# Summing the four bilinear corners inside the TensorE transposes of a deformable convolution's last layer

## The chip, the cores and the metric

One core of one Trainium2 chip runs the whole program in one launch. The metric is the device time in microseconds of one execution; lower is better. The kernel before was timed three times.

## The reference

The input is x, float32, 16 images of 64 channels by 56 x 56 pixels. Four layers follow, each adding its result to x after a group normalisation: an attention over all pixels, a deformable convolution, a diagonal LSTM, and a second, adaptive deformable convolution. The change is in the last one. There, small convolutions give every pixel nine sampling positions and a mask; each position takes a bilinear mean of four neighbouring pixels, and a 3 x 3 convolution with stride 3 runs over the sampled values:

```python
x_off = g_lt[:, None] * gather(q_lt_x, q_lt_y) + g_rb[:, None] * gather(q_rb_x, q_rb_y) \
      + g_lb[:, None] * gather(q_lt_x, q_rb_y) + g_rt[:, None] * gather(q_rb_x, q_lt_y)
mm = (m * ad_m).transpose(0, 2, 3, 1)[:, None]
x_off = x_off * mm
...
return conv2d(x_off, w_conv, None, ks, 0)
```

For one pixel and one of the nine taps this is a sum of four corners, each of 64 channels, each times its own weight.

## The kernel before, in words

All tensors are float32. Images go in 8 pairs (two images fill the 128 partitions as 2 x 64 channels). The pixels of an image go in 7 chunks of 448 (NCH = 7); a chunk of a pair is 896 pixels, that is 7 tiles of 128 pixels (TPC = 7). So the last layer has 8 x 7 x 7 = 392 tiles. Its tiles and semaphores bear the prefix d_; the first sampled layer, b_, is built by the same function `sampled_layer` (line 131) with `att` set, since it interleaves the attention with the sampling.

A table in DRAM holds, for every pixel, the 64 channels of that pixel and of its three neighbours: one row of 256 floats holds all four corners. A tile goes through five engines:

- GpSimd (line 405, `body`): a memset of a one-column tile and a wait on it drain the queue (lines 414, 415); then a wait until the buffer is free (line 416, `samples_ready`); then nine indirect DMAs (line 420), one per tap, each of which fetches 128 rows into GB, the tile `gathered`. GB has G_BUFS = 4 buffers; tile t of a chunk uses buffer t % 4. Since 7 is no multiple of 4, tiles 0 to 2 of a chunk use the buffer that was used three tiles before, tile 3 one from seven tiles before, and tiles 4 to 6 one from four tiles before (BACK, line 233).
- VectorE: `weigh_corners` (line 877) multiplies the 128 x 2304 values in place by the weights W4, which lie in PSUM; `add_columns` (line 885) adds the halves of the corners, 128 x 1152 values, in place; `add_rows` (line 890) adds what is left into the tile S (`sample`, two buffers of 128 x 576) and so frees the buffer of GB.
- TensorE: `turn_samples` (line 531) transposes S in five pieces, four of 128 x 128 and one of 128 x 64, into PSUM banks 5 and 7, which hold one tile at a time.
- ScalarE: `evict_samples` (line 695) copies these to the tile ST (`sampleT`, lines 699 and 700).
- TensorE, after the seventh tile: `apply_taps` (line 542) multiplies by the taps' weights, ten matmuls of 448 columns, onto 64 partitions for each image; VectorE adds the result to x (`finish_sampling`, line 908) and SP stores it.

Each engine's order is written out by hand. On TensorE a chunk begins, after a wait for the result of the chunk before, with the convolution that gives the next chunk's offsets (`offsets`, line 430, nine matmuls) and its transposes (`turn_offsets`, line 437); the seven turns follow, with four transposes for the next pair's table behind the third and the fifth (`turn_rows`, line 449), and then the taps. On VectorE a chunk is a list of 21 steps (`chunk`, line 940): step 3t multiplies tile t, step 3t + 1 and 3t + 2 add; the positions of the next chunk are computed in `place`, `split` and `index_rows` (lines 781, 818, 829) ahead of steps 6, 8 and 10. A chunk ends with `finish_sampling`, and the next begins with `corner_weights` (line 847), which writes W4.

At a change of pair, VectorE and TensorE first normalise the pair after it (`normalize_for_sampling`, line 756): x is loaded into the buffer of the pair that has just been finished, the LSTM's two results h are added (lines 766 and 769), statistics are taken, and the normalised image is written; TensorE waits for that in `prepare_norm` (line 445). There are seven such changes, at the starts of pairs 0 to 6.

Of the kernel before, what the change touches and what calls it, by code (L numbers as in the profile page):

```python
# [25 lines left out]
P = 128  # L26
C = 64
# [7 lines left out]
TAPS = 9  # L35
TPC = 2 * CH // P
# [11 lines left out]
G_BUFS = 4  # L48
# [7 lines left out]
def wait_apart(eng, sem, value):  # L56

    eng.wait_ge(sem, value)  # L58
    eng.nop(nofuse=True)  # L59
# [71 lines left out]
def sampled_layer(nc, sem, PS, K, tag, x, xin, hs, out, tables, groups, taps, adaptive, pairs, att=None, xs=None):  # L131
# [17 lines left out]
    with ExitStack() as ctx:  # L149
        def sb(name, shape, dt=F32):  # L150
            return ctx.enter_context(nc.sbuf_tensor(tag + name, shape, dt))
# [10 lines left out]
        GB = sb("gathered", [P, G_BUFS, TAPS, 4 * C])  # L162
# [1 line left out]
        OW = sb("ow", [P, TAPS, C])  # L164
        OB = sb("ob", [C, 1])
        WK = sb("wk", [P, 5, C])
        S = sb("sample", [P, 2, TAPS * C])
        DRAIN = sb("drain", [P, 1])
        OM = sb("om", [C, C + CH + C])
        OMT = sb("omT", [P, TPC, 32])  # L170
# [13 lines left out]
        weighed = sm("weighed"); corners_ready = sm("corners_ready")  # L184
        gathered = [sm(f"gathered{n}") for n in range(G_BUFS)]
        samples_ready = sm("samples_ready"); samplesT_mm = sm("samplesT_mm"); samplesT_ready = sm("samplesT_ready")
# [40 lines left out]
        RG = TJ // 2  # L227
        OWN = 35 if adaptive else 10
        ZEROED = 3 + NB + (1 if att else 0)
        OWN_ATT = Norm.OWN + 2 * NCH  # L230
        W_DMAS = 4 * len(groups) + 2 + (4 if att else 0)

# [146 lines left out]
        @block.gpsimd  # L379
        def _(pool):  # L380
            pool.memset(OW[:, :, :], 0.0).then_inc(zeroed, 1)  # L381
            pool.memset(OB[:, :], 0.0).then_inc(zeroed, 1)
            pool.memset(OM[:, :], 0.0).then_inc(zeroed, 1)

            pool.sem_inc(g_ready, 1)
            pool.sem_inc(y_ready, 1)
            pool.sem_inc(y_stored, 1)
            pool.sem_inc(samples_ready, TPC)
            pool.sem_inc(samplesT_mm, 2)
            pool.sem_inc(samplesT_ready, 1)  # L390
            pool.sem_inc(conv_done, 1)
            pool.sem_inc(coords_ready, 1)
            pool.sem_inc(omT_mm, 1)
            pool.sem_inc(weighed, 1)
            if att:
                pool.sem_inc(skg_ready, 1)
                pool.sem_inc(right_ready, 1)
                pool.sem_inc(left_stored, 1)
                pool.sem_inc(right_stored, 1)
                pool.memset(WV[:, :], 0.0).then_inc(zeroed, 1)  # L400
                pool.sem_inc(relu_done, 1)
                pool.sem_inc(sum_done, A_BUFS)
                pool.sem_inc(xin_ready, 1)

            def body(i, m, b, q, nxt):
                if m is None:
                    return
                wait_apart(pool, table_written, m + 1)
                for j in range(NCH):
                    c = m * NCH + j  # L410
                    wait_apart(pool, coords_ready, q + j + 1)
                    for t in range(TPC):
                        g = t % G_BUFS
                        pool.memset(DRAIN[:, :], 0.0).then_inc(pool_drained, 1)  # L414
                        wait_apart(pool, pool_drained, c * TPC + t + 1)
                        wait_apart(pool, samples_ready, c * TPC + t + 1 - BACK[t] + TPC)
                        for k in range(TAPS):
                            n = (j * TPC + t) * TAPS + k
                            ix = IU[b][:, n:n + 1]
                            pool.indirect_dma_start(GB[:, g, k, :], None, tables[b],  # L420
                                                    bass.IndirectOffsetOnAxis(ap=ix, axis=0)).then_inc(gathered[g], 16)

            rounds(pool, lambda m, b, q: None, body)

        @block.tensor
        def _(pe):
# [104 lines left out]
            def turn_samples(c, t, q):  # L531
                if t == 0:
                    pe.wait_ge(omT_ready, q + 1)
                pe.wait_ge(samples_ready, c * TPC + t + 1 + TPC)
                pe.wait_ge(samplesT_ready, c * TPC + t + 1)
                for s in range(5):
                    n = P if s < 4 else C
                    mm = pe.transpose(PS[0:n, 5 + 2 * (s // 4), (s % 4) * P:(s % 4 + 1) * P],  # L538
                                      S[:, t % 2, s * P:s * P + n], K.ident[:, :])
                mm.then_inc(samplesT_mm, 1)  # L540

            def apply_taps(c):
# [66 lines left out]
        def _(act):  # L609
# [85 lines left out]
            def evict_samples(c, t):  # L695
                if t == 0:
                    act.wait_ge(conv_done, c + 1)
                act.wait_ge(samplesT_mm, c * TPC + t + 3)
                act.activation(ST[:, 0:4, t * P:(t + 1) * P], PS[:, 5, :].rearrange("p (s f) -> p s f", s=4), ACT.Copy)  # L699
                act.activation(ST[0:C, 4, t * P:(t + 1) * P], PS[0:C, 7, 0:P], ACT.Copy).then_inc(samplesT_ready, 1)  # L700

# [49 lines left out]
        def _(v):  # L751
# [95 lines left out]
            def corner_weights(c, q):  # L847

                v.wait_ge(coords_ready, q + 2)
                flat = "p t k -> p (t k)"  # L850
                for n, (yw, xw) in enumerate(((LO, WL), (HI, WL), (LO, WH), (HI, WH))):
                    ins = v.tensor_tensor(W4[:, :, n], yw[:, 0].rearrange(flat), xw[:, :, :].rearrange(flat), ALU.mult)
                ins.then_inc(corners_ready, 1)
                v.wait_ge(corners_ready, c + 1)
# [69 lines left out]
            def body(i, m, b, q, nxt):  # L924
# [15 lines left out]
                def chunk(j, last):  # L940
                    for k in range(3 * TPC):
                        if m is not None:
                            c, t = m * NCH + j, k // 3
                            if k == 3 * (TPC - 1) and att and i is None:
                                skew_pair(j)
                            if k == 0:
                                corner_weights(c, q + j - 1)
                            to = (j + 1, b) if not last else (0, nxt[1]) if nxt else None
                            if to and k == 6:
                                own = Count(q + j, OWN)  # L950
                                place(q + j, to[0], own)
                            if to and k == 8:
                                split(own)
                            if to and k == 10:
                                index_rows(*to, own)
                            if k % 3 == 0:
                                weigh_corners(c, t)
                            elif k % 3 == 1:
                                add_columns(c, t)
                            else:  # L960
                                add_rows(c, t)
                    if i is not None:
                        finish_attention(i * NCH + j, j)
                    if m is not None:
                        finish_sampling(m * NCH + j, j, b)
# [386 lines left out]
```

## Time and profile before

| | |
|---|---|
| median of 3 runs | 13,330.09 us (13,321.09 to 13,341.04) |
| the profiled execution | 13,316.38 us |
| its span, first to last instruction | 13,314.6 us |
| busy share: TensorE matmul, VectorE, ScalarE, GpSimd | 58%, 46%, 41%, 56% |
| indirect transfers of the last layer on GpSimd | 3528, 3743.9 us busy, 1061 ns each |
| mean granted clock of TensorE | 0.751 |

The attention and the first sampled layer take the first part of the span, the LSTM the part from some 5.5 to 8.1 ms, and the last layer the rest, from some 8.2 ms on. In the rows below, an idle time after a bar or in square brackets is the time that the engine stood still ahead of the instruction, and the arrow names what ended it; "issue" means that nothing in the profile did. The granted clock is a share of 2.4 GHz: 1.00 is 2.4 GHz and 0.50 is 1.2 GHz, its two levels.

### The profile page before, as it was taken

The page shows a single profiled execution, that of the slowest core. Times are in us where ns is not written, and L with a number is a line of the kernel's source. Part 1 is how long each engine was busy: PE and PEld are TensorE (multiplying, and loading weights), DVE is VectorE, ACT ScalarE, POOL GpSimd, SP SyncE. Part 2 cuts the span into 40 slices and gives each one's busy share as a digit, 9 for nine tenths or more (in the row PEclk, how much of TensorE's full clock was granted, in tenths as well). Part 3 has the DMA queues.
Part 4 walks back from the last instruction along what each step waited for, and adds up shares of the span by engine and source line. Part 5 has one row for each costly group of instructions (what it writes and reads, how often), then busy time and mean ns, then how long its engine had stood idle before and what let it go on. Part 6 is the DMA issues. An engine that isn't in the chain of part 4 may idle for free. (4 is left out here: it accounts for less than half of the span.)

```text
span 13314.6 us, 107699 instructions
## 1 busy us (share of the span) xinstructions
PE 7733.9 (58%) x26294; PEld 3101.8 (23%) x26294; DVE 6167.8 (46%) x8183; ACT 5428.7 (41%) x8343; POOL 7494.9 (56%) x7857
## 2 busy tenths in 40 slices
PE   7887878787787878433888883333332332332332
PEld 2222222222222222111444441111111111111111
DVE  2445454444545454453444443454544454545444
ACT  6655646565565556312888882111111111111100
POOL 0375757576675757573000002777777777777776
PEclk9888889888888888666999996565565665665665
DMA  0232323233333323475222226343434343433332
GB/s 8 65 99 91 99 92 99 92 98 94 98 96 93 99 91 98 123 183 126 57 57 56 58 55 123 101 120 101 121 100 121 101 121 100 121 101 102 101 96 90
DMA packets 1169070, 1280.20 MB, mean 96 GB/s; under 512 B 795966, under 2 KB 924414, under 8 KB 1164670
## 3 DMA queue, kind: packets, MB, share of 16 engines
q0 software_dynamic: 338688, 925.30, 23.3%
q1 hardware_dynamic: 815710, 347.84, 11.3%
q10 hardware_dynamic: 14368, 3.21, 0.1%
q8 instruction: 167, 2.74, 0.1%
q14 instruction: 137, 1.12, 0.0%
HBM read 1080.00 MB, written 195.82 MB: 96 GB/s over the span
## 5 line engine op out<-in xcount | busy, mean ns | idle before, releaser
L420 POOL DMA_INDIRECT d_gathered<-table,d_iu x3528 | 3743.9, 1061 | 1301.8 <-issue 969.7
L420 POOL DMA_INDIRECT b_gathered<-table,b_iu x3528 | 3639.4, 1032 | 1305.8 <-issue 973.6
L538 PE MATMUL PS<-ident,d_sample 128*128 128x128 f32 (+1 forms) x1960 | 497.2, 416 | 3134.1 <-DVE d_sample L895 2983.4
L883 DVE TENSOR_TENSOR b_gathered<-b_gathered,PS 128x2304 f32<-128x2304 f32 x392 | 1000.9, 2553 | 1653.2 <-DMA b_gathered<-table,b_iu 1643.1
L883 DVE TENSOR_TENSOR d_gathered<-d_gathered,PS 128x2304 f32<-128x2304 f32 x392 | 1001.0, 2554 | 1629.1 <-DMA d_gathered<-table,d_iu 1619.3
L516 PE MATMUL PS<-b_key 64*128 64x448 f32 (+1 forms) x5600 | 1569.9, 642 | 8.9 <-ACT b_values L684 6.4
L699 ACT ACTIVATE d_sampleT<-PS 128x512 f32<-128x512 f32 x392 | 233.1, 595 | 3247.2 <-PE PS L538 3247.2
L690 ACT ACTIVATE b_weights<-PS 128x896 f32<-128x896 f32 (+1 forms) x1400 | 1269.3, 907 | 668.7 <-PE PS L516 667.2
L526 PE MATMUL PS<-b_weights,b_values 128*64 128x448 f32 (+1 forms) x5600 | 1445.7, 601 | 9.9 <-ACT b_weights L693 9.7
L693 ACT ACTIVATE b_weights<-b_weights 128x896 f32<-128x896 f32 (+1 forms) x1400 | 1330.4, 950 | 44.6
L1174 ACT ACTIVATE l_gates<-PS,l_gate_bias 64x448 f32<-64x448 f32 x1792 | 1125.6, 628 | 31.1 <-PE PS L1151 2.3
L538 PEld LDWEIGHTS PS<-ident,d_sample 128*128 128x128 f32 (+1 forms) x1960 | 327.8, 201 | 3281.6 <-issue 3042.7
L1150 PE MATMUL PS<-l_x_and_h,l_gate_weights 128*128 128x448 f32 x1792 | 900.3, 586 | 230.7 <-ACT l_gates L1174 219.6
L381 POOL MEMSET d_ow<- 128x576 f32 x1 | 0.6, 578 | 1831.1 <-POOLq L1045 1831.1
L538 PE MATMUL PS<-ident,b_sample 128*128 128x128 f32 (+1 forms) x1960 | 397.1, 349 | 1064.7 <-DVE b_sample L895 1057.0
L1151 PE MATMUL PS<-l_x_and_h,l_gate_weights 128*128 128x448 f32 x1792 | 872.9, 570 | 0.0
L414 POOL MEMSET b_drain<- 128x1 f32 x392 | 46.0, 117 | 1111.3 <-SPq L59 1044.7
L516 PEld LDWEIGHTS PS<-b_key 64*128 64x128 f32 (+1 forms) x5600 | 462.4, 199 | 850.0 <-issue 850.0
L699 ACT ACTIVATE b_sampleT<-PS 128x512 f32<-128x512 f32 x392 | 231.0, 589 | 1015.8 <-PE PS L538 1015.8
L548 PE MATMUL PS<-d_sampleT,d_wk 128*64 128x448 f32 (+1 forms) x1120 | 585.5, 676 | 47.1 <-ACT d_sampleT L700 47.1
L538 PEld LDWEIGHTS PS<-ident,b_sample 128*128 128x128 f32 (+1 forms) x1960 | 259.6, 167 | 1334.4 <-issue 1332.9
L526 PEld LDWEIGHTS PS<-b_weights,b_values 128*64 128x64 f32 (+1 forms) x5600 | 299.8, 143 | 1053.7 <-issue 1053.7
(222 smaller groups left out, 9609.4 us busy)
## 6 DMA issues: line engine op xcount, KB each, us to landing
b_gathered<-table,b_iu POOLq DMA_INDIRECT x3528
d_gathered<-table,d_iu POOLq DMA_INDIRECT x3528, 2.8
l_x_and_h<-xs SPq DMA_DIRECT2D x224, 224.0 KB, 3.6
hs<-l_hT SPq DMA_DIRECT2D x224, 224.0 KB, 2.4
d_h<-hs SPq DMA_DIRECT2D x32, 1554.0 KB, 28.0
table<-b_table_rows SPq DMA_DIRECT2D x208, 128.0 KB, 1.9
table<-d_table_rows SPq DMA_DIRECT2D x208, 128.0 KB, 2.4
xs<-b_key SPq DMA_DIRECT2D x14, 1568.0 KB, 17.8
```

The source lines that it names most:

```text
L420: pool.indirect_dma_start(GB[:, g, k, :], None, tables[b], bass.IndirectOffsetOnAxis(ap=ix, axis=0)).then_inc(gathered[g], 16)
L516: mm = pe.matmul(PS[0:keys(k), 2 * (k % S_BUFS) + a, 0:CH], KEY[r, 0, k * P:k * P + keys(k)], KEY[r, 0, j * CH:(j + 1) * CH], start=True, ...
L526: mm = pe.matmul(PS[a * C:(a + 1) * C, 4, 0:CH], VT[0:n, k, a * C:(a + 1) * C], AW[0:n, k % A_BUFS, a, :], start=(k == 0), stop=(k == QT - 1),
L538: mm = pe.transpose(PS[0:n, 5 + 2 * (s // 4), (s % 4) * P:(s % 4 + 1) * P], S[:, t % 2, s * P:s * P + n], K.ident[:, :])
L548: mm = pe.matmul(PS[a * C:(a + 1) * C, 7, 0:CH], WK[0:n, s, :], ST[0:n, s, a * CH:(a + 1) * CH], start=(s == 0), stop=(s == 4), skip_group ...
L690: act.activation(AW[0:n, k % A_BUFS], PS[0:n, 2 * (k % S_BUFS):2 * (k % S_BUFS) + 2, 0:CH], ACT.Relu).then_inc(relu_done, 1)
L693: act.activation(AW[0:n, k % A_BUFS], AW[0:n, k % A_BUFS], ACT.Square).then_inc(squared, 1)
L699: act.activation(ST[:, 0:4, t * P:(t + 1) * P], PS[:, 5, :].rearrange("p (s f) -> p s f", s=4), ACT.Copy)
L883: v.tensor_tensor(g4, g4, w4, ALU.mult).then_inc(weighed, 1)
L1150: pe.matmul(o, A[:, d, p, 0, :], R[:, b, d, lo:lo + HALF], start=True, stop=False)
L1151: pe.matmul(o, A[:, d, p, 1, :], R[:, b, d, lo + 1:lo + 1 + HALF], start=False, stop=True)\
L1174: ins = act.activation(GS[ROW[d], half, g, :], PS[r, q, 0:HALF], ACT.Tanh if g == 2 else ACT.Sigmoid, bias=GBIAS[r, g:g + 1])
```

## The change

In the last layer alone, the two sums on VectorE are left out, and the tile S with them. TensorE takes the weighted corners from GB themselves: for each of nine taps it multiplies four blocks of 128 pixels by 64 channels by the identity matrix and lets them add up in PSUM, so that one chain of four matmuls both sums the corners and turns them. That is 36 matmuls of 64 by 128 where there were five transposes. Two taps share a piece of 128 partitions in PSUM; the inner loop alternates between its two halves. GpSimd's wait for a free buffer is now on `samplesT_mm`, which TensorE raises after a turn, and TensorE's is on `weighed`, which VectorE raises after a multiply. VectorE waits for its own last multiply before it writes new corner weights.

```diff
--- before.py
+++ after.py
@@ -164,7 +164,7 @@
         OW = sb("ow", [P, TAPS, C])
         OB = sb("ob", [C, 1])
         WK = sb("wk", [P, 5, C])
-        S = sb("sample", [P, 2, TAPS * C])
+        S = sb("sample", [P, 2, TAPS * C]) if att else None
         DRAIN = sb("drain", [P, 1])
         OM = sb("om", [C, C + CH + C])
         OMT = sb("omT", [P, TPC, 32])
@@ -227,6 +227,7 @@
         RG = TJ // 2
         OWN = 35 if adaptive else 10
         ZEROED = 3 + NB + (1 if att else 0)
+        TURNED = 2 if att else TPC
         OWN_ATT = Norm.OWN + 2 * NCH
         W_DMAS = 4 * len(groups) + 2 + (4 if att else 0)
 
@@ -386,7 +387,7 @@
             pool.sem_inc(y_ready, 1)
             pool.sem_inc(y_stored, 1)
             pool.sem_inc(samples_ready, TPC)
-            pool.sem_inc(samplesT_mm, 2)
+            pool.sem_inc(samplesT_mm, TURNED)
             pool.sem_inc(samplesT_ready, 1)
             pool.sem_inc(conv_done, 1)
             pool.sem_inc(coords_ready, 1)
@@ -413,7 +414,10 @@
                         g = t % G_BUFS
                         pool.memset(DRAIN[:, :], 0.0).then_inc(pool_drained, 1)
                         wait_apart(pool, pool_drained, c * TPC + t + 1)
-                        wait_apart(pool, samples_ready, c * TPC + t + 1 - BACK[t] + TPC)
+                        if att:
+                            wait_apart(pool, samples_ready, c * TPC + t + 1 - BACK[t] + TPC)
+                        else:
+                            wait_apart(pool, samplesT_mm, c * TPC + t + 1 - BACK[t] + TURNED)
                         for k in range(TAPS):
                             n = (j * TPC + t) * TAPS + k
                             ix = IU[b][:, n:n + 1]
@@ -531,12 +535,22 @@
             def turn_samples(c, t, q):
                 if t == 0:
                     pe.wait_ge(omT_ready, q + 1)
-                pe.wait_ge(samples_ready, c * TPC + t + 1 + TPC)
+                if att:
+                    pe.wait_ge(samples_ready, c * TPC + t + 1 + TPC)
+                else:
+                    pe.wait_ge(weighed, c * TPC + t + 2)
                 pe.wait_ge(samplesT_ready, c * TPC + t + 1)
                 for s in range(5):
                     n = P if s < 4 else C
-                    mm = pe.transpose(PS[0:n, 5 + 2 * (s // 4), (s % 4) * P:(s % 4 + 1) * P],
-                                      S[:, t % 2, s * P:s * P + n], K.ident[:, :])
+                    if att:
+                        mm = pe.transpose(PS[0:n, 5 + 2 * (s // 4), (s % 4) * P:(s % 4 + 1) * P],
+                                          S[:, t % 2, s * P:s * P + n], K.ident[:, :])
+                        continue
+                    for r in range(4):
+                        for e in range(n // C):
+                            mm = pe.matmul(PS[e * C:(e + 1) * C, 5 + 2 * (s // 4), (s % 4) * P:(s % 4 + 1) * P],
+                                           GB[:, t % G_BUFS, 2 * s + e, r * C:(r + 1) * C], K.ident[:, :],
+                                           start=(r == 0), stop=(r == 3), skip_group_check=True)
                 mm.then_inc(samplesT_mm, 1)
 
             def apply_taps(c):
@@ -695,7 +709,7 @@
             def evict_samples(c, t):
                 if t == 0:
                     act.wait_ge(conv_done, c + 1)
-                act.wait_ge(samplesT_mm, c * TPC + t + 3)
+                act.wait_ge(samplesT_mm, c * TPC + t + 1 + TURNED)
                 act.activation(ST[:, 0:4, t * P:(t + 1) * P], PS[:, 5, :].rearrange("p (s f) -> p s f", s=4), ACT.Copy)
                 act.activation(ST[0:C, 4, t * P:(t + 1) * P], PS[0:C, 7, 0:P], ACT.Copy).then_inc(samplesT_ready, 1)
 
@@ -847,6 +861,8 @@
             def corner_weights(c, q):
 
                 v.wait_ge(coords_ready, q + 2)
+                if not att:
+                    v.wait_ge(weighed, c * TPC + 1)
                 flat = "p t k -> p (t k)"
                 for n, (yw, xw) in enumerate(((LO, WL), (HI, WL), (LO, WH), (HI, WH))):
                     ins = v.tensor_tensor(W4[:, :, n], yw[:, 0].rearrange(flat), xw[:, :, :].rearrange(flat), ALU.mult)
@@ -955,6 +971,8 @@
                                 index_rows(*to, own)
                             if k % 3 == 0:
                                 weigh_corners(c, t)
+                            elif not att:
+                                continue
                             elif k % 3 == 1:
                                 add_columns(c, t)
                             else:
```

## Rows read from the trace of the kernel before

**Rows 1.** The chain that ended last, by engine.

```profile
POOL 28%; issue 10%; DVE 0%; DMA 0%; SPq 0%; POOLq 0%; PE 0%; ACT 0%; ACTq 0%; DVEq 0%
```

**Rows 2.** Groups by line, then line 420's ns min/median/max.

```profile
L420 POOL DMA_INDIRECT d_gathered<-table,d_iu x352 | 365.9, 1040 | 130.6 <-issue 97.8 <-POOL d_drain L414 32.8
...
L420 POOL DMA_INDIRECT d_gathered<-table,d_iu x3333: 940/946/6716, 8399.8 to 13199.8; - x197
```

**Rows 3.** Timeline of one tile: start us, us, engine, line.

```profile
9804.58 1.32 PE L538 MATMUL PS<-ident,d_sample 128*128 128x128 f32 x5 [12.27 <-DVE d_sample L895]
...
9806.43 0.26 ACT L700 ACTIVATE d_sampleT<-PS 64x128 f32<-64x128 f32 x1
...
9811.15 2.55 DVE L883 TENSOR_TENSOR d_gathered<-d_gathered,PS 128x2304 f32<-128x2304 f32 x1 [6.70 <-DMA d_gathered<-table,d_iu]
...
9812.52 0.94 POOL L420 DMA_INDIRECT d_gathered<-table,d_iu  x1 [0.30 <-issue]
...
9814.40 1.35 DVE L888 TENSOR_TENSOR d_gathered<-d_gathered 128x1152 f32<-128x1152 f32 x1
9815.02 1.54 POOL L420 DMA_INDIRECT d_gathered<-table,d_iu  x1 [0.30 <-issue]
9815.87 0.76 DVE L895 TENSOR_TENSOR d_sample<-d_gathered 128x576 f32<-128x576 f32 x1
```

**Rows 4.** Timeline of GpSimd at a change of pair.

```profile
9478.02 0.12 POOL L414 MEMSET d_drain<- 128x1 f32 x1
...
9482.82 1.71 POOL L420 DMA_INDIRECT d_gathered<-table,d_iu  x1 [0.30 <-issue]
...
9490.78 0.12 POOL L414 MEMSET d_drain<- 128x1 f32 x1
...
9533.57 1.86 POOL L420 DMA_INDIRECT d_gathered<-table,d_iu  x1 [0.30 <-issue]
...
9538.24 1.93 POOL L420 DMA_INDIRECT d_gathered<-table,d_iu  x1 [0.30 <-issue]
9540.17 0.11 POOL L414 MEMSET d_drain<- 128x1 f32 x1
```

**Rows 5.** Timeline of the other engines there.

```profile
9479.77 2.55 DVE L883 TENSOR_TENSOR d_gathered<-d_gathered,PS 128x2304 f32<-128x2304 f32 x1 [7.94 <-DMA d_gathered<-table,d_iu]
...
9484.73 1.33 PE L538 MATMUL PS<-ident,d_sample 128*128 128x128 f32 x5 [11.44 <-DVE d_sample L895]
...
9486.90 10.90 PE L548 MATMUL PS<-d_sampleT,d_wk 128*64 128x448 f32 x20 [0.84 <-ACT d_sampleT L700]
...
9530.47 8.42 PE L434 MATMUL PS<-d_gp,d_ow 128*64 x18 [3.50 <-DVE d_gp L774]
...
9541.43 0.76 PE L538 MATMUL PS<-ident,d_sample 128*128 128x128 f32 x5 [1.06 <-ACT d_omT L625]
```

**Rows 6.** Timeline of TensorE, from one chunk to the next.

```profile
9764.60 1.32 PE L538 MATMUL PS<-ident,d_sample 128*128 128x128 f32 x5 [11.55 <-DVE d_sample L895]
...
9788.13 0.76 PE L538 MATMUL PS<-ident,d_sample 128*128 128x128 f32 x5 [1.06 <-ACT d_omT L625]
```

**Rows 7.** TensorE bursts; then ns min/median/max of line 548.

```profile
3010.91 0.97 PE L526 MATMUL PS<-b_weights,b_values 128*64 128x448 f32 x4
...
9766.76 5.49 PE L548 MATMUL PS<-d_sampleT,d_wk 128*64 128x448 f32 x7 [0.84 <-ACT d_sampleT L700]
...
9773.56 2.85 PE L548 MATMUL PS<-d_sampleT,d_wk 128*64 128x448 f32 x7
...
L548 PEld LDWEIGHTS PS<-d_sampleT,d_wk x1060: 129/137/232, 8401.9 to 13132.4; 128*64 128x64 f32 x142, 64*64 64x64 f32 x35
L548 PE MATMUL PS<-d_sampleT,d_wk x1060: 536/540/1010, 8401.9 to 13132.8; 128*64 128x448 f32 x142, 64*64 64x448 f32 x35
```

**Rows 8.** Windows: busy us of PE, PEld, DVE, ACT, POOL; granted clock, DMA.

```profile
9534.00:9543.00 9.00, 6.33 (x27) 2.56 (x24) 6.38 (x8) 3.16 (x9) 6.88 (x7) 1.00 1.20 198
9544.00:9594.00 50.00, 14.35 (x45) 8.59 (x46) 30.61 (x48) 7.23 (x17) 37.20 (x39) 0.50 0.96 183
```

## The prediction, made before the result was known

> **What bounds the kernel now.** I read the chain that ended last first: 28% of the span is GpSimd at the indirect transfers of line 420 of the last layer, and another 10% is "issue", the engine's own pause between two of them; no other engine has 1% [rows 1]. So in the last layer GpSimd sets the pace and the other four engines run beside it. The groups say the same from inside: in a stretch with no change of image pair, all 130.6 us of GpSimd's idle time ahead of these transfers come from its own issue and its own drain memset, none from another engine's semaphore [rows 2]. It never waits for a buffer.
>
> A transfer's mean is 1040 ns there, its median 946 [rows 2]. The timeline of one tile shows where the 94 ns come from. A transfer takes 0.94 us while VectorE multiplies corners by weights (line 883, one operand in PSUM). The one that runs into the two sums (lines 888 and 895, both operands in SBUF) takes 1.54, and it ends at 9816.56, with the second sum, which began 0.1 us after the first ended, done by 9816.63 [rows 3]. So the sums, off the critical path by their own 2.1 us, lengthen the engine that is on it.
>
> **The change, part by part.** *Sums removed.* 392 tiles lose 1.35 + 0.76 us of VectorE each [rows 3], which beside GpSimd is worth nothing by itself. What counts is the stretch: 3528 transfers × (1.040 − 0.946) us = 331.6 us [rows 2]. The stretch of a transfer under the h additions at a change of pair is not in that mean and stays. A tile costs GpSimd 12.76 us with one transfer of 1.71 in it [rows 4]; with that one at 0.95 it is 12.0. A chunk of seven tiles goes from 7 × (12.0 + 9 × 0.094) = 89.9 to 84.0 us.
>
> *Matrix work added.* Five transposes become 36 matmuls of 128 columns by 64 per tile. A float32 matmul is two records in this trace (ten matmuls of line 548 are 20 records), so 72. At the high clock seven records of 448 columns take 2.85 us, a step of (2.85 − 0.54)/6 = 0.385; at the low clock 5.49, a step of (5.49 − 1.01)/6 = 0.747 [rows 7]. By columns (128/448) a step is 0.110 or 0.213 us. Whether the two column halves run side by side is the unknown. The nearest row is line 526 of the first layer, where two adjacent matmuls go to the same two halves: four records take 0.97 us, where one after the other they would need 3 × 0.385 + 0.54 = 1.70 [rows 7]. They run in pairs. So a tile is 32 pair steps and 8 single ones: 40 steps, 4.6 us high and 8.8 us low with the last one's tail. If nothing ran in pairs it would be 72 steps, 8.1 or 15.6 us. I take pairs, since that row has the same halves and the same order.
>
> *Which clock.* Today a tile's 1.3 us burst runs low; the last taps burst stayed low for its first 5.5 us and then rose [rows 7]. A turn that starts low and does the same takes 5.5 + (8.8 − 5.5)/2 = 7.2 us. I use 7.2, with 4.6 and 8.8 as its ends.
>
> *Does it fit beside GpSimd?* On TensorE a chunk is 22.2 us from the last turn's end to the next chunk's first turn (taps, offsets and the waits between) [rows 6], two groups of four transposes for the table (2 × 1.1 by the 1.32 of five), six hand-overs while ScalarE empties the one PSUM bank (0.8 from a turn's end to the copy's end [rows 3], 1.0 with the signals), and seven turns: 30.3 + 7 × 7.2 = 80.7 us, under 84.0. It fits, with little room: from 7.7 us a turn it would not.
>
> *The buffer is freed later.* GpSimd's wait moves from the sum to the turn, and behind it stand the nine transfers of a tile and everything after. Inside a chunk a turn ends 1.75 + 2.55 + 7.2 = 11.5 us after its gather (1.75 from the gather's end to the multiply [rows 4, 5]), and its buffer is wanted 3 × 12.0 = 36 us after it, 24 across a chunk's end. The first turn of a chunk starts 22.2 us after the last one's end, so 34 us after the last gather, and ends by 34 + 7.2 = 41; its buffer is wanted at 4 × 12.0 = 48. No wait.
>
> At a change of pair there is one. The last gather ends at 9478.02 and the fifth tile of the new pair wants the first tile's buffer at 9540.17 [rows 4]. Today the sums free it in time. In the new kernel the first turn must, and that stands behind the taps, the write, the load and normalisation of the next images, the offsets convolution and its transposes: it starts at 9541.43 [rows 5]. Ahead of it the old pair's last turn starts 2.3 us sooner (9482.4, behind the multiply, for 9484.73) but lasts 7.2 for 1.3, and the 20 tap records after it, already at the high clock, take 20 × 0.385 = 7.7 for 10.9 [rows 5]: together + 0.4. With everything low it is + 5.2. The turn itself comes just as the clock falls (1.00 up to 9543, 0.50 from 9544 [rows 8]), so 4.6 to 8.8 us; I take 6.7. It ends at 9541.8 + 6.7 = 9548.5. GpSimd, whose stretched transfers of 1.71, 1.86 and 1.93 lose 2.7 us, wants it at 9537.5. New wait: 11 us (9 to 18), at seven changes of pair: 77 us (62 to 125).
>
> *Edits at no cost.* The new wait of the corner weights on `weighed` is for VectorE's own last multiply, and VectorE has just waited for the taps, far later. ScalarE's copies and SP's issues are unchanged. At the very end of the kernel the longer turn is paid back by the faster taps (the same + 0.4).
>
> **Sum**, against the profiled execution's own 13,316.4 us: − 331.6 + 77 = 13,062. The three runs' median is 13.7 us above that execution; added, **13,076**. With the bounds of the wait, 13,061 to 13,124.
>
> **A rule against it.** The spacing of line 548's records equals their columns, with the next weight load (0.137 us) inside it [rows 7]: loads are hidden. The Trainium skill, "TensorE: Matmul & The Clock Gate", Part 3 (The mechanism), says that a weight load overlaps running matmuls only when the row group differs, and here every load spans all rows. By that rule no load would be hidden; that is rival C. This trace disagrees with it.
>
> **The rivals.** *A, all of the gain and no wait* (the buffers cover the change of pair, since the chain ahead of the first turn shortens): 13,330 − 332 = 12,998. For it, the wait is only 11 us; against it, each link of the chain is in the rows.
>
> *B, TensorE becomes the bound, slower.* Its place is the chunk's cycle, 30.3 + 7 × turn. From 7.7 us a turn it eats the gain, from 8.5 (89.9 us a chunk, as now) the kernel gets slower. With every turn at the low clock, 8.8: 91.9 us, 2.0 × 56 chunks = + 112: 13,442. Without pairs at the low clock it would be far worse. For it, the clock is low in most of today's chunk [rows 8]; against it, dense bursts raise it [rows 7] and a TensorE that has become the bound is dense. In between, at 8.2 a turn, part of the gain is left: 87.7 a chunk, − 2.2 × 56 = 13,207.
>
> *C, weight loads not hidden:* 72 × (0.110 + 0.137) = 17.8 us a turn, 154.9 a chunk, + 65 × 56 = 3,640: 16,970. Against it, rows 7.
>
> *D, it doesn't free GpSimd:* if the stretch came with any VectorE work, and not the sums, it stays, and only the waits are added: 13,330 + 77 = 13,407. Against it, the 0.94 under the multiply [rows 3].
>
> **How the numbers follow.** Forecast 0.76, A 0.08, part of the gain 0.05, B 0.07, C 0.01, D 0.03. A measurement of this kernel can tell some 0.2% (27 us) from no change. Faster: forecast, A and most of the partial case, 0.87; same, the rest of it, 0.02; slower, B, C and D, 0.11. The range reaches down to A with a little for the runs' scatter, 12,990, and up through the forecast's own bounds to the partial case, 13,210; some 1.1 in 10 is left out.
>
> **What would show it.** Right: the transfer's mean in mid-pair near 0.95 us; the matrix records of the turn in pairs, a turn of 4.6 to 8.8 us and a granted clock above the 0.50 that the middle of a chunk has today [rows 8]; GpSimd waiting for the turn some 9 to 18 us at each of seven changes of pair, and nowhere else; a chunk of 84 us in between. Wrong: GpSimd waiting for TensorE at every chunk (B), transfers still stretched (D), no wait at the changes of pair (A).

## The result, and the profile after

Median of eight runs 13,078.98 us (13,056.08 to 13,085.13), against 13,322.92 (13,309.68 to 13,341.04) in eight runs of the kernel before: a ratio of 0.9815, 95% interval 0.9804 to 0.9825. The profiled execution took 13,073.25 us, its span 13,071.4; before, the span was 13,314.6. So 243.2 us of span have to be accounted for. Line 424 is now the transfers, 551 the turn, 562 the taps, 438 the offsets convolution and 899 the multiply.

First the chain that ended last, by engine. Of GpSimd's 28% [rows 1] five points are gone; TensorE, which had none, has 3%.

```profile
POOL 23%; issue 9%; PE 3%; DVE 2%; DMA 1%; SPq 1%; POOLq 0%; ACT 0%; ACTq 0%; DVEq 0%
```

Next the groups by line (busy us, mean ns | idle time ahead, and what ended it): the transfers over the whole run, and then in a stretch with no change of pair, the answer to [rows 2].

```profile
L424 POOL DMA_INDIRECT d_gathered<-table,d_iu x3528 | 3416.7, 968 | 1377.6 <-issue 967.2 <-POOL d_drain L415 318.1 <-PE PS L551 92.4
...
L424 POOL DMA_INDIRECT d_gathered<-table,d_iu x302 | 285.7, 946 | 111.5 <-issue 83.1 <-POOL d_drain L415 28.4
```

In mid-pair the mean has come down to 946 ns, the old median, so no transfer is stretched there any more, and no other engine stands among the releasers. Over the whole run one does: TensorE's turn. The waits of GpSimd (us in total, times, longest) show that those waits are few and long:

```profile
POOL d_gathered L424 <- PE PS L551: 92.4, 18, 15.0
```

Seven of the 18 stand at the fifth tile after a change of pair, and take 15.0, 11.6, 10.5, 11.2, 11.2, 11.0 and 11.6 us; the other eleven, though put down to the turn, are the pause of some 0.9 us that every tile has. One of the seven places, in the timeline (start us, us, engine, line), the counterpart of [rows 4] and [rows 5]:

```profile
9429.38 0.12 POOL L415 MEMSET d_drain<- 128x1 f32 x1
...
9433.80 6.74 PE L551 MATMUL PS<-ident,d_gathered 128*64 128x128 f32 x72 [6.04 <-DVE d_gathered L899]
...
9441.38 8.16 PE L562 MATMUL PS<-d_sampleT,d_wk 128*64 128x448 f32 x20 [0.84 <-ACT d_sampleT L714]
...
9461.06 5.95 DVE L780 TENSOR_TENSOR d_x<-d_x,d_h 128x3136 f32<-128x3136 f32 x1 [10.86 <-DMA d_x<-x]
9461.83 6.00 POOL L424 DMA_INDIRECT d_gathered<-table,d_iu  x1 [0.30 <-issue]
9467.03 5.83 DVE L783 TENSOR_TENSOR d_x<-d_x,d_h 128x3080 f32<-128x3080 f32 x1
9468.13 5.56 POOL L424 DMA_INDIRECT d_gathered<-table,d_iu  x1 [0.30 <-issue]
...
9479.15 1.92 DVE L788 TENSOR_SCALAR d_gp<-d_x,d_gn_group,d_gn_rstd 128x3136 f32<-128x3136 f32 x1
9479.65 2.23 POOL L424 DMA_INDIRECT d_gathered<-table,d_iu  x1 [0.30 <-issue]
...
9481.68 9.12 PE L438 MATMUL PS<-d_gp,d_ow 128*64 x18 [3.60 <-DVE d_gp L788]
...
9488.14 0.11 POOL L415 MEMSET d_drain<- 128x1 f32 x1
...
9493.35 4.58 PE L551 MATMUL PS<-ident,d_gathered 128*64 128x128 f32 x72 [1.06 <-ACT d_omT L639]
9498.70 0.99 POOL L424 DMA_INDIRECT d_gathered<-table,d_iu  x1 [10.45 <-PE PS L551]
```

The old pair's last gather ends at 9429.38. Four tiles later, at 9488.14, GpSimd is ready for the first tile's buffer. TensorE starts the turn that frees it at 9493.35, behind taps, the load of the next x, the h additions, normalisation and offsets, and GpSimd goes on at 9498.70. Two transfers of 6.00 and 5.56 us stand in between: they lie under the h additions, which the change left alone.

The turn itself is on TensorE's side of the trace. The first row is its group, the second its records by ns min/median/max; then the records that touch the first 0.42 us of one turn; then a turn after a wait and a turn close behind another.

```profile
L551 PE MATMUL PS<-ident,d_gathered 128*64 128x128 f32 x28224 | 2248.9, 319 | 1280.2 <-DVE d_gathered L899 1128.0
...
L551 PEld LDWEIGHTS PS<-ident,d_gathered x28224: 132/137/232, 8278.1 to 13058.9; 128*64 128x64 f32 x199
...
9647.58 0.66 PE L551 MATMUL PS<-ident,d_gathered 128*64 128x128 f32 x8 [1.06 <-ACT d_omT L639]
...
9621.87 6.25 PE L551 MATMUL PS<-ident,d_gathered 128*64 128x128 f32 x72 [4.54 <-DVE d_gathered L899]
...
9653.09 4.55 PE L551 MATMUL PS<-ident,d_gathered 128*64 128x128 f32 x72 [0.93 <-ACT d_sampleT L714]
```

2248.9 us over 392 tiles are 5.74 us a turn. Eight records start in 0.42 us, two in each step, and the steps behind the first are 0.109 us: they run in pairs, and 40 such steps and a tail make the 4.55 us of the fastest turn. A weight load takes 0.137 us and still fits into steps of 0.109, so loads are hidden.

The windows (busy us of PE, PEld, DVE, ACT, POOL; granted clock; DMA), over the same 50 us as the second line of [rows 8], which here begin 51 us behind the first turn and not 3, and then over a stretch as near to that turn as there:

```profile
9544.00:9594.00 50.00, 37.06 (x338) 25.54 (x336) 20.01 (x48) 7.89 (x19) 36.13 (x43) 0.90 0.36 109
...
9497.00:9547.00 50.00, 36.21 (x459) 32.14 (x457) 18.95 (x32) 7.68 (x17) 34.96 (x41) 0.90 0.91 174
```

In both the granted clock is 0.90 where it was 0.50, mostly the upper of the two levels (2.4 GHz) for the lower (1.2 GHz), with TensorE busy for 36 to 37 us of 50, for 14.35.

**The account.** Transfers 3743.9 to 3416.7 us: - 327.2. Idle time ahead of them 1301.8 to 1377.6: + 75.8. The layer's first gather begins 7.3 us later than before, 4 us of that ahead of the layer in code that is the same; after the last gather 0.9 us more. The sum is - 243.2, the whole difference of the spans.

### The profile page after: what moved, and what is told of

Its sections match the earlier page's. It is cut to its first block and busy times, and to the rows that moved or that the text cites. A ratio compares the mean times of both kernels' runs of the same rounds, so it can differ in the third digit from the quotient of the medians.

```text
span 13071.4 us, 158352 instructions
## 1 busy us (share of the span) xinstructions
PE 9332.5 (71%) x52558; PEld 4859.1 (37%) x52558; DVE 5350.1 (41%) x7399; ACT 5429.5 (42%) x8343; POOL 7171.9 (55%) x7857
## 5 line engine op out<-in xcount | busy, mean ns | idle before, releaser
L424 POOL DMA_INDIRECT d_gathered<-table,d_iu x3528 | 3416.7, 968 | 1377.6 <-issue 967.2
L551 PE MATMUL PS<-ident,d_gathered 128*64 128x128 f32 x28224 | 2248.9, 319 | 1280.2 <-DVE d_gathered L899 1128.0
L551 PEld LDWEIGHTS PS<-ident,d_gathered 128*64 128x64 f32 x28224 | 2157.8, 166 | 1365.8 <-DVE d_gathered L899 1212.4
L1168 PEld LDWEIGHTS PS<-l_x_and_h,l_gate_weights 128*128 128x128 f32 x1792 | 347.2, 203 | 591.8 <-ACT l_gates L1192 330.2
```

Of the source, the lines that this page charges most:

```text
L424: pool.indirect_dma_start(GB[:, g, k, :], None, tables[b], bass.IndirectOffsetOnAxis(ap=ix, axis=0)).then_inc(gathered[g], 16)
L551: mm = pe.matmul(PS[e * C:(e + 1) * C, 5 + 2 * (s // 4), (s % 4) * P:(s % 4 + 1) * P], GB[:, t % G_BUFS, 2 * s + e, r * C:(r + 1) * C], K. ...
L1168: pe.matmul(o, A[:, d, p, 0, :], R[:, b, d, lo:lo + HALF], start=True, stop=False)
```

## The experiments

The theory: what was gained is the stretch of transfers under two VectorE sums whose operands lie in SBUF, and what was lost is a wait at each change of pair, since a buffer is now freed by a turn behind a long chain. Rivals: the stretch comes with any VectorE work; the wait belongs to a bound TensorE; the turn fits only because of the order of its matmuls. All times stand beside the kernel before on the same chip (13,328 to 13,333 us).

**1. Seven buffers.** A tile then wants the buffer of the tile seven back, not four, so at a change of pair the first turn has three more tiles of time.

```diff
+    G_BUFS = 4 if att else 7
-        GP = [sb(f"gp{n}", [P, GPW]) for n in range(NB)]
+        GP = [sb(f"gp{n}", [P, GPW if att else 3392]) for n in range(NB)]
```

The second line only makes room for the buffers.

> The changed kernel with seven buffers instead of four in the last layer, one for each tile of a chunk (the padded images are cut to 3392 columns to make room). My theory: the seven waits of GpSimd at the changes of pair, 75.8 us above the usual 0.9 us, are for the buffer alone, so they go: about 13,003 us (12,995 to 13,015), no pause over 2 us between the drain memset and the first transfer of a tile. Rival: the wait only changes its name, since GpSimd then waits at the same place for positions or for the table, or TensorE's chain ends later anyway: within 15 us of the changed kernel, 13,065 to 13,090.

Measured: 12,992.83 us (12,981.47 to 12,993.81, five runs), ratio 0.9748 (0.9735 to 0.9761), 2 us below the expected range. The group of transfers, and GpSimd's waits for the turn:

```profile
L425 POOL DMA_INDIRECT d_gathered<-table,d_iu x3528 | 3414.9, 968 | 1287.0 <-issue 971.5 <-POOL d_drain L416 303.0 <-PE PS L552 12.5
...
POOL d_gathered L425 <- PE PS L552: 12.5, 15, 0.8
```

No wait is longer than 0.8 us, and the seven chunks with a change of pair take GpSimd 94 us for 106. TensorE's work is the same, so the waits were for a buffer. The gain is a little more than the 75.8 us of waits, as the idle time came out 14.8 us below even the kernel before: the usual pause ahead of a tile is 0.846 us for 0.884 on average. The trace shows where: with four buffers GpSimd's sequencer runs one more register instruction ahead of 252 of the 392 tiles, and their pause is 0.896 us in the median; ahead of the other 140, and of all tiles with seven buffers, it does not, and the pause is 0.834. 252 × 0.062 = 15.6 us. With seven buffers the count that a tile waits for is the same in the code as the one its drain has just waited for, so there is nothing to compute; that this is the reason is argued from the code alone.

**2. The first turn ahead of the offsets, four buffers.** TensorE and ScalarE do the first turn of a chunk and its copy before the next offsets, not behind them.

```diff
             def sampling_chunk(m, b, q, nxt, j, last):
+                if not att:
+                    pe.wait_ge(y_ready, m * NCH + j + 1)
+                    turn_samples(m * NCH + j, 0, None)
                 if nxt or not last:
...
-                for t in range(TPC):
+                for t in range(0 if att else 1, TPC):
```

> The changed kernel with the first turn of every chunk moved ahead of the offsets convolution on TensorE and its copy ahead of the offsets' on ScalarE; still four buffers. My theory: at a change of pair the first turn then stands behind the multiply (in the kernel before, 9530.7 + 2.6 = 9533.3) and no longer behind 8.4 us of convolution and 2.5 us of transposes and copies; it ends at 9538 to 9541 where GpSimd wants the buffer at 9537.5. The wait falls from 11 us to 0 to 3 us: 13,003 to 13,025 us. Rival: what delays the first turn is the multiply, not its place on TensorE, or the later offsets delay the positions of the next chunk: no gain, 13,079 us or more.

Measured: 13,059.68 us (13,048.89 to 13,067.01, five runs), ratio 0.9799 (0.9786 to 0.9813). This missed: some 35 us above the expected range. GpSimd at one change of pair, its fifth and sixth tile (the timeline, the rows that name the turn), and all waits for the turn:

```profile
9499.05 0.94 POOL L424 DMA_INDIRECT d_gathered<-table,d_iu  x1 [2.72 <-PE PS L551]
9514.08 1.01 POOL L424 DMA_INDIRECT d_gathered<-table,d_iu  x1 [3.97 <-PE PS L551]
...
POOL d_gathered L424 <- PE PS L551: 75.6, 31, 5.7
```

The wait at the fifth tile fell from 11 us to between 2.0 and 5.0, and another of 4.0 to 5.7 took its place at the sixth: that tile's buffer hangs on the second turn, which still stands behind the offsets. I had moved the one turn that GpSimd named and not asked which was late next. The chain was right, the cure was too short: a buffer helps every tile, an earlier turn one.

**3. The kernel before, with the sums' second operand taken from PSUM.** This leaves out the corners' sum: each sum adds a corner weight instead of the second corner. VectorE's instructions, sizes and waits stay.

```diff
-                v.tensor_tensor(gx[:, :, 0:P], gx[:, :, 0:P], gx[:, :, P:2 * P], ALU.add).then_inc(weighed, 1)
+                other = gx[:, :, P:2 * P] if att else W4[:, t * TAPS:(t + 1) * TAPS, 0:1].to_broadcast([P, TAPS, P])
+                v.tensor_tensor(gx[:, :, 0:P], gx[:, :, 0:P], other, ALU.add).then_inc(weighed, 1)
```

(and the same in the second sum)

> The kernel before, its two sums of the last layer kept in number, size and place, but with the second operand read from PSUM (the corner weights) instead of SBUF; what is summed is not the corners. My theory: only an instruction with both operands in SBUF lengthens a transfer, so the transfers of the last layer fall from 1061 to about 968 ns and, with no wait added, the time is 13,323 - 327 = 12,996 us (12,985 to 13,010). Rival (D of the prediction): any work on VectorE lengthens them: 13,323 us, 1061 ns.

Measured: 13,008.63 us (13,002.61 to 13,011.79, four runs), ratio 0.9761 (0.9746 to 0.9776). The timeline of one tile and the group of transfers:

```profile
9604.08 1.35 DVE L889 TENSOR_TENSOR d_gathered<-d_gathered,PS 128x1152 f32<-128x1152 f32 x1
9604.49 0.95 POOL L420 DMA_INDIRECT d_gathered<-table,d_iu  x1 [0.30 <-issue]
9605.56 0.76 DVE L897 TENSOR_TENSOR d_sample<-d_gathered,PS 128x576 f32<-128x576 f32 x1
9605.74 0.95 POOL L420 DMA_INDIRECT d_gathered<-table,d_iu  x1 [0.30 <-issue]
...
L420 POOL DMA_INDIRECT d_gathered<-table,d_iu x3528 | 3413.1, 967 | 1303.1 <-issue 969.6 <-POOL d_drain L414 325.9 <-DVE d_sample L897 7.6
```

The two VectorE instructions take their old 1.35 and 0.76 us [rows 3], but the transfer beside them takes 0.95 for 1.54. So it isn't VectorE work as such: it is the second operand in SBUF. And without the change's matrix work no wait at a change of pair is longer than 2.3 us. The Trainium skill says in "SBUF — State Buffer", section "SBUF: two separate sides", that a VectorE instruction with two SBUF inputs and a GpSimd instruction that reads SBUF exclude each other at a shared port pair: the one that starts first has it for its whole length. The traces agree in one direction: a transfer, which reads its indices from SBUF, takes 0.95 us with one SBUF operand beside it and 1.54 with two. The other direction doesn't show: in the kernel before, 262 of the 392 first sums began while a transfer ran, and they took 1.34 to 1.39 us, no more than the other 130 (1.36 to 1.42).

**4. The changed kernel, with two sums of the old sizes put back.** They add halves of the padded image into a scratch tile that nobody reads.

```diff
                             elif not att:
-                                continue
+                                n = P if k % 3 == 1 else C
+                                v.wait_ge(samples_ready, c * 2 * TPC + 2 * t + k % 3 - 1 + TPC)
+                                v.tensor_tensor(D[:, 0:TAPS * n], GP[b][:, 0:TAPS * n], GP[b][:, TAPS * n:2 * TAPS * n], ALU.add)\
+                                    .then_inc(samples_ready, 1)
```

> The changed kernel with two sums of the old sizes put back on VectorE at the old places, from the padded image into a scratch tile that nobody reads. My theory: two operands in SBUF are enough, whatever tile they lie in; the transfers rise from 968 to about 1060 ns, + 327 us, and since GpSimd comes later to the change of pair its seven waits shrink by some 2.7 us each: about 13,390 us (13,350 to 13,420). Rival: the stretch came from sums and transfers working on the same buffer: 13,079 us, 968 ns.

Measured: 13,355.70 us (13,341.88 to 13,364.65, ten runs), ratio 1.0019 (1.0010 to 1.0028). The group:

```profile
L425 POOL DMA_INDIRECT d_gathered<-table,d_iu x3528 | 3689.7, 1046 | 1376.3 <-issue 969.6 <-POOL d_drain L416 322.4 <-PE PS L552 84.2
```

276.7 us more than the changed kernel, of which 3689.7 - 3416.7 = 273.0 are the transfers'. The sums alone bring the stretch back, although they touch no buffer of the transfers. The mean is 1046, not the old 1061 over the whole run: nearly as many transfers begin under these sums (444 for 448), but on average 0.55 us into the first sum for 0.42, so less of it is left to hold them. With 3, the gain has its cause from both sides.

**5. Neighbouring matmuls to the same half.** The inner loops are exchanged, so that per two taps eight records go to the lower half of the PSUM partitions and then eight to the upper.

```diff
-                    for r in range(4):
-                        for e in range(n // C):
+                    for e in range(n // C):
+                        for r in range(4):
```

> The changed kernel with the two inner loops of the turn exchanged: the four corners of one tap, all into one half of PSUM's partitions, and then those of the next tap. Same matmuls, same sums, but neighbours no longer go to different halves. My theory: the halves ran side by side (40 steps of 0.109 us, 4.55 us a turn at the high clock) and now do so no more: 72 steps, 8.1 us at the high clock and up to 15.6 at the low one. A chunk on TensorE is 19.5 us between last and first turn, two table groups, six hand-overs of 0.9 and seven turns: 27.0 + 7 x 8.1 = 83.7 us, even with GpSimd's 83.6; the waits at the changes of pair grow by 3 to 5 us each. 13,100 to 13,350 us, TensorE waited for in every chunk where a turn starts low. Rival: the pairs were only an order of records and the turn is bound by issue: 4.6 to 7.5 us a turn, 13,079 us.

Measured: 13,081.60 us (13,076.77 to 13,085.95, four runs), ratio 0.9814 (0.9799 to 0.9829): the time of the changed kernel. One turn in the timeline, then the records that touch its first 0.42 us, and those that touch the 1.0 us behind that:

```profile
9508.88 5.00 PE L551 MATMUL PS<-ident,d_gathered 128*64 128x128 f32 x72 [0.93 <-ACT d_sampleT L714]
...
9508.88 0.62 PE L551 MATMUL PS<-ident,d_gathered 128*64 128x128 f32 x4 [0.93 <-ACT d_sampleT L714]
...
9509.12 1.37 PE L551 MATMUL PS<-ident,d_gathered 128*64 128x128 f32 x18
```

The theory's claim fell. At first the records come one by one, four in 0.42 us where the changed kernel had eight, and then 18 are seen in a stretch of 1.0 us, mostly two at a time. So TensorE starts the upper half's records beside the lower half's last four although they stand behind them; the trace doesn't name the halves, and this is read from the four single records and the order of the loop. A turn costs 5.00 us for 4.55 at best, 6.08 for 5.74 on average, and there is room for that.

**6. Experiment 1, with the h additions in seven pieces of eight image rows.** It is tried as a version, and tests whether a transfer is held by one VectorE instruction at a time.

```diff
-                    v.tensor_tensor(xv, xv, column_ap(HD[:, 0, :], 0, [[H + 1, H], [H, W]]), ALU.add).then_inc(own_add, 1)
+                    for h in range(0, H, 8):
+                        ins = v.tensor_tensor(xv[:, h:h + 8], xv[:, h:h + 8],
+                                              column_ap(HD[:, 0, :], h * (H + 1), [[H + 1, 8], [H, W]]), ALU.add)
+                    ins.then_inc(own_add, 1)
```

(and the same for the second addition)

> The kernel with seven buffers, and at a change of pair the two additions of h (5.9 us each, both operands in SBUF) cut into seven pieces of 8 image rows each, same sums. My theory: a transfer is held until the VectorE instruction that is running ends, so two transfers lose 10 us in all to two long ones; with pieces of 0.9 us some eight transfers lose 0.4 us each, 3 to 4 us a change: 6.5 us less at seven changes, 12,993 - 45 = 12,948 us (12,935 to 12,970). Rival: pieces that follow each other without a gap hold a transfer as one long instruction does: 12,993 us, two transfers of 5 to 7 us a change.

Measured: 12,944.23 us (12,942.06 to 12,951.80, five runs), ratio 0.9711 (0.9698 to 0.9724), the best of all. A change of pair in the timeline, and the group:

```profile
9427.16 6.35 DVE L782 TENSOR_TENSOR d_x<-d_x,d_h 128x448 f32<-128x448 f32 x7 [11.46 <-DMA d_x<-x]
9427.86 1.12 POOL L425 DMA_INDIRECT d_gathered<-table,d_iu  x1 [0.30 <-issue]
9429.28 1.48 POOL L425 DMA_INDIRECT d_gathered<-table,d_iu  x1 [0.30 <-issue]
9431.71 1.75 POOL L425 DMA_INDIRECT d_gathered<-table,d_iu  x1 [0.83 <-POOL d_drain L416]
9433.54 6.23 DVE L789 TENSOR_TENSOR d_x<-d_x,d_h 128x448 f32<-128x448 f32 x7
...
L425 POOL DMA_INDIRECT d_gathered<-table,d_iu x3528 | 3368.0, 955 | 1287.0 <-issue 970.3 <-POOL d_drain L416 304.7 <-PE PS L552 10.8
```

The additions became a little longer (6.35 + 6.23 us for 5.95 + 5.83), but transfers of 6.00 and 5.56 us became several of 1.1 to 1.75: the transfers lose 46.9 us (3414.9 to 3368.0), 6.7 at each change of pair. So it is one instruction that holds a transfer, not the run of them.

**7. All matmuls of the lower half first, then all of the upper.**

```diff
-                for s in range(5):
...
+                    for e, s in [(0, 0), (0, 1), (0, 2), (0, 3), (0, 4), (1, 0), (1, 1), (1, 2), (1, 3)]:
+                        for r in range(4):
```

> The changed kernel with all 20 matmuls of a turn that go to the lower half of PSUM's partitions first, and the 16 that go to the upper half behind them. The last run showed that the two halves still overlap when eight records of one go ahead of the other; here forty do. My theory: the overlap is between the halves, and TensorE can only use it as far ahead as its queue holds; if that is short of forty records a turn comes near 72 steps, 6 to 8 us at the high clock against 4.55; a chunk on TensorE (27.0 + 7 x 8 = 83 us at most) still fits beside GpSimd's 83.6, so the time is 13,079 plus longer waits at seven changes of pair, 13,090 to 13,150 us. Rival: the turn's time doesn't hang on the halves at all (4.55 to 5 us at the high clock in any order): 13,079 us.

Measured: 13,114.38 us (13,111.23 to 13,118.58, four runs), ratio 0.9838 (0.9822 to 0.9855). One turn, the records that touch a stretch of 1.0 us near its start, and the waits:

```profile
9604.01 7.67 PE L551 MATMUL PS<-ident,d_gathered 128*64 128x128 f32 x72 [0.93 <-ACT d_sampleT L714]
...
9604.80 1.36 PE L551 MATMUL PS<-ident,d_gathered 128*64 128x128 f32 x11
...
POOL d_gathered L424 <- PE PS L551: 151.0, 52, 19.1
```

Now 11 records stand in a stretch that held 18 in experiment 5, one at a time, and a turn takes 7.66 us at least, 7.96 on average. One by one, 72 records would take 72 × 0.109 = 7.85 us and a tail; so only some four run beside others, by their start times around the change from the lower half to the upper. The change does need halves that take turns, within a few records. The kernel lost 35 us and no more: the waits at the changes of pair grew to 13.4 to 19.1 us, and chunks without one still take 83.6, as 7.96 lies just under the break-even of TensorE's cycle.

**8. Each turn done twice**, with the same result.

```diff
-                for s in range(5):
+                for s in (0, 1, 2, 3, 4) if att else (0, 1, 2, 3, 4, 0, 1, 2, 3, 4):
```

> The changed kernel with each turn done twice, the second time over the first (same result). My theory (the chunk's cycle of rival B, with the terms measured since: 19.5 + 2.1 + 6 x 0.9 + 7 turns): a turn of 9.0 us at the high clock gives 27.0 + 63 = 90.0 us a chunk against GpSimd's 83.6, + 6.4 us in 49 chunks; where the pair changes TensorE has 33 us more between the turns, 123 against 106, + 17 us in seven: 13,079 + 314 + 119 = 13,510 us (13,430 to 13,700), and GpSimd waits for the turn in every chunk. Rival: four buffers and the gaps on TensorE take it up: 13,080 to 13,200 us, waits at the changes of pair only.

Measured: 13,434.91 us (13,425.05 to 13,447.42, four runs), ratio 1.0077 (1.0060 to 1.0094), at the low end of the expected range. The chain by engine, the group, and the waits in a stretch without a change of pair:

```profile
PE 32%; issue 2%; ACT 2%; DVE 2%; DMA 1%; POOL 1%; SPq 1%; ACTq 0%; DVEq 0%; POOLq 0%
...
L424 POOL DMA_INDIRECT d_gathered<-table,d_iu x3528 | 3409.2, 966 | 1733.1 <-issue 970.9 <-PE PS L551 518.9 <-POOL d_drain L415 243.2
...
POOL d_gathered L424 <- PE PS L551: 25.9, 7, 4.5
```

The chain has moved from GpSimd to TensorE, and GpSimd waits for the turn in mid-pair too. A turn takes 9.09 us on average; by the changed kernel's other terms, 27.0 + 7 × 9.09 = 90.6 us a chunk, measured 87.5 to 89.4. So what would have made this change slower exists, and was one doubling of the turn away.

## Why the prediction held where it did, and where it missed

*The stretch.* Predicted - 331.6 us, by 94 ns on each of 3528 transfers; measured - 327.2. Experiments 3 and 4 show the cause. Rival D is out. One reading on the way was wrong: the transfer of [rows 3] does not end "with the second sum" but 0.81 us after the first (9814.40 + 1.35 = 9815.75), and the second runs beside its last part. In the trace before, 376 transfers of the layer begin under a first sum, and 373 of them end 0.80 to 0.84 us after it; what they take above 946 ns makes 300.8 us. The 72 that begin under a second sum add 29.5. The forecast didn't hang on which of the two it was.

*The turn.* The step of 0.110 us and the pairs were right (0.109, 4.55 us at its fastest). The term that was mis-sized is the clock's share: "starts low and does the same takes 5.5 + ..." gave 7.2 us, and the turns took 5.74 on average, none the 8.8 of the low level (4.55 to 7.53). I sized it by a burst of taps after short transposes, where TensorE had been nearly idle. In the changed kernel the second and third turn of a chunk mostly follow 0.93 us behind the one before, and all but two of these 112 take 4.55 us; after a wait of 3 us or more a turn takes 5.9 to 7.5, so the engine is slowed only in part. "The turn itself comes just as the clock falls" held at five of the seven changes of pair: the granted clock fell within 0.5 us of the first turn's start and was up again before its end (0.73 over the turn), and the turn took 6.16 to 6.24 us for the 6.7 that I had put in. At the change shown and at the first of the layer the clock stayed up and it took 4.58. One of the five:

```profile
10100.44 6.23 PE L551 MATMUL PS<-ident,d_gathered 128*64 128x128 f32 x72 [1.06 <-ACT d_omT L639]
```

*The reason for the pairs* was that "that row has the same halves and the same order". The halves do matter. The same order isn't needed: eight records apart still run in pairs (experiment 5); it is lost when 40 of one half stand ahead of 32 of the other (experiment 7). The conclusion stood on a reason that was too narrow.

*Does it fit?* Between the last turn and the first one 19.5 us for 22.2, since the taps too ran at the higher clock; a hand-over 0.9 for 1.0. So TensorE's cycle is 19.5 + 2.1 + 6 × 0.9 = 27.0, and with seven turns 67.2 us for the 80.7 predicted, under GpSimd's 83.6 for 84.0. There were 16 us of room, not 3, and the break-even is (83.6 - 27.0)/7 = 8.1 us a turn, not 7.7. Experiment 7 stays just under it, and 8 goes over: rival B's place was right.

*The wait.* Predicted 11 us at each of seven changes, 77; measured + 75.8. The chain was right; that the number agrees so closely is in part luck. At the change shown the first turn starts 63.97 us after the last gather (63.8 predicted), and GpSimd wants its buffer 58.76 after (59.5 predicted); the turn is 2.1 us shorter than I had it. Two things that I left out all but cancel: 0.77 us from the turn's end to the next transfer, and the pause of 0.9 that each tile has anyway. That leaves 10.45 - 0.9 = 9.6 us here. At the five changes with a turn of 6.2 it is 10.1 to 10.7, and the mean, 10.8, is raised by the first change of the layer (15.0 - 0.9 = 14.1). Elsewhere no wait above 1.2 us, as predicted; rival A is out, and experiment 1 shows what it would have taken.

*Not in the sum:* the 7.3 us by which the first gather was late. Runs of one kernel differ by up to 31 us, so this can be scatter.

*Rival C* is out by the steps of 0.109 us with loads of 0.137 in them. The rule of the Trainium skill, "TensorE: Matmul & The Clock Gate", Part 3 (The mechanism), by which these loads would not overlap, is not what this trace shows; here the measurement decides.

## What to carry to other kernels

When the engine that sets the pace is slowed by a neighbour's instructions, what counts is where that neighbour's operands lie and how long one instruction runs; read it from the same transfer with and without the neighbour. When a buffer's release moves to another engine, look at the place where that engine's queue is longest, and ask for every buffer what is late next: more buffers cured here what moving one turn did not. A chunk's cycle on the engine that receives the work (its fixed part, and so many times the new step) gives a break-even that can be checked by doing the step twice.

## What the runs showed of the hardware that was not expected

A transfer that begins under certain VectorE instructions is held until the one that is running ends, and needs some 0.8 us more: at the change of pair shown the transfers of 6.00 and 5.56 us end 0.82 and 0.83 us after the additions of lines 780 and 783, and one of 2.23 us ends 0.81 after the normalisation of line 788, which has one image as its operand. So it isn't only sums of two images that hold it. The multiply of 2.55 us, with one operand in PSUM, and the statistics of line 92 (0.6 us a piece, one image) do not: no transfer that begins under them in the changed kernel takes more than 0.96 us. What sets the normalisation apart from the statistics is open. Cutting a long instruction into pieces helps although the pieces together run longer (experiment 6).

TensorE overlaps matmuls to different halves that don't neighbour each other, but only some four records ahead: 5.00 us a turn at eight records a half, 7.66 at all records of one half first, 4.55 in alternation.

At the first change of the layer GpSimd waits 15.0 us where the others wait 10.5 to 11.6, and the trace shows the link that is longer: the h additions, which wait for the load of x, begin 35.9 us after GpSimd's first tile, for 29.9 to 31.7 at the other six. SP's issue of that load takes 14.55 us there and 0.37 at the change shown. Why SP takes so long is open, and so is why the clock stays up through the first turn at two changes and falls at five.
